# Expert choice of a top-2 mixture: 13 VectorE operations instead of 26, the rest on GpSimd

**Profile.** The page is one execution under the profiler, slowest core; times in us unless marked ns, Lnnn a source line. Parts: engine busy times, 40 slices in busy tenths (PEclk is TensorE's granted clock), DMA queues, the critical chain, the costliest instruction groups (busy, mean ns, idle before and its releaser), DMA issues. The chain is left out here.

```text
span 2252.5 us, 53329 instructions
## 1 busy us (share of the span) xinstructions
PE 2106.4 (94%) x16914; PEld 1175.1 (52%) x16914; DVE 1841.2 (82%) x4370; ACT 1528.6 (68%) x3169; POOL 1048.7 (47%) x1650
## 2 busy tenths in 40 slices
PE   5999999999999999999999999999969999899996
PEld 2333333334333333334333333333339999899996
DVE  6899999999999999999999999999925445345664
ACT  1777777777777777777777777777646566466552
POOL 3204454454445455454445455444246577455542
PEclk7999999999999999999999999999989999999997
DMA  5223323132323323232323323223162223222586
GB/s 127 48 44 63 60 58 76 36 71 45 69 53 72 61 53 74 37 70 51 67 52 68 71 43 74 39 60 57 40 190 70 71 71 86 78 71 71 159 253 178
DMA packets 135695, 171.09 MB, mean 76 GB/s; under 512 B 31568, under 2 KB 101592, under 8 KB 135414
## 3 DMA queue, kind: packets, MB, share of 16 engines
q1 hardware_dynamic: 118582, 134.25, 27.9%
q0 software_dynamic: 16896, 34.12, 4.3%
HBM read 64.86 MB, written 48.87 MB: 50 GB/s over the span
## 5 line engine op out<-in xcount | busy, mean ns | idle before, releaser
L1009 DVE TENSOR_REDUCE sb_m_red<-banks 128x1 f32<-128x512 f32 x2048 | 1318.8, 678 | 85.6 <-PE banks L1531 79.7
L848 ACT ACTIVATE sb_arena_a<-banks 128x512 f32<-128x512 f32 x2048 | 1088.7, 600 | 329.4 <-PE banks L1555 325.7
L1555 PE MATMUL banks<-sb_arena_b 64*128 64x512 f32 x2048 | 788.7, 460 | 21.5 <-DVE sb_res L1068 9.6
L1531 PE MATMUL banks<-sb_arena_b 62*128 62x512 f32 x2048 | 741.9, 448 | 40.4 <-DVE sb_m_red L1009 27.4
L1531 PEld LDWEIGHTS banks<-sb_arena_b 62*128 62x128 f32 x2048 | 340.7, 188 | 571.7 <-DVE sb_m_red L1009 468.5
L1572 PE MATMUL banks<-sb_arena_a,sb_arena_d 128*32 128x512 f32 x4096 | 546.0, 605 | 11.0 <-DVE sb_o_t L1041 9.3
L777 POOL DMA_INDIRECT sorted_rows<-sb_rows,sb_place x256 | 250.8, 980 | 343.3 <-PE banks L1555 325.4
L1555 PEld LDWEIGHTS banks<-sb_arena_b 64*128 64x128 f32 x2048 | 331.6, 185 | 139.5 <-ACT sb_arena_a L848 95.5
L821 POOL DMA_INDIRECT expert_out<-sb_arena_d x272 | 271.6, 999 | 242.6 <-DVE sb_arena_d L1401 178.1
L1685 PE MATMUL banks<-sb_arena_d,sb_arena_c 128*128 128x128 f32 x2176 | 290.4, 277 | 1.2 <-ACT sb_arena_d L954 0.7
L1694 PE MATMUL banks<-sb_arena_c 128*128 128x128 f32 x2176 | 289.0, 276 | 0.0
(11 more groups left out here) (167 smaller groups left out, 1597.4 us busy)
## 6 DMA issues: line engine op xcount, KB each, us to landing
sb_arena_b<-sb_arena_c SPq DMA_DIRECT2D x768, 64.0 KB, 2.3
sb_arena_d<-sorted_rows SPq DMA_DIRECT2D x272, 66.0 KB
sb_x_in<-in_x_dram SPq DMA_DIRECT2D x16, 512.0 KB, 3.9
sb_res<-in_x_dram SPq DMA_DIRECT2D x16, 512.0 KB, 3.6
sb_x_all<-sb_res SPq DMA_DIRECT2D x16, 512.0 KB, 3.1
expert_out<-sb_arena_d POOLq DMA_INDIRECT x272
sorted_rows<-sb_rows,sb_place POOLq DMA_INDIRECT x256
sb_arena_a<-in_L_ffn_w_dram SPq DMA_DIRECT2D x4, 1024.0 KB, 7.4
```

Source lines behind the costliest of these rows:

```text
L848: nc.scalar.activation(probs[:, u % PRING, :], front("score", b, u), ACT.Exp, scale=SCALE).then_inc(exp_done, 1)
L1009: nc.vector.tensor_reduce(out=m_red[:, s % 2, at:at + 1], in_=ps_max[:, m % MRING, :], axis=AX.X, op=ALU.max).then_inc(max_taken, 1)
L1531: nc.tensor.matmul(ps_max[:, m % MRING, :], qs[rows_of, g, l, half * HALF + t * P:half * HALF + (t + 1) * P], ks[rows_of, g, l, kh * HALF: ...
L1555: nc.tensor.matmul(to, ks[rows_of, g, l, i * P:(i + 1) * P], qs[rows_of, g, l, half * HALF:(half + 1) * HALF], start=True, stop=True).then ...
```

**Old kernel.**

- median of 3 runs: 2254.86 us
- the profiled execution: 2254.34 us, span 2252.5 us, granted clock 0.981
- TensorE matmul (PE) busy: 2106.4 us, 94%
- VectorE (DVE) busy: 1841.2 us, 82%
- ScalarE (ACT) busy: 1528.6 us, 68%
- GpSimd (POOL) busy: 1048.7 us, 47%
- weight load (PEld) busy: 1175.1 us, 52%

**Task.**

```python
x = x + conv_ref(_ln_c(x), Wq, Wk, Wv, Wproj, bproj)        # softmax attention per image, + bias
t = to_tokens(x)                                            # (16, 1024, 128)
t = t + ffn_ref(_ln_t(t), w_gating, w1, w2)
...
raw_gates = softmax(einsum('bnd,de->bne', x, w_gating), axis=-1)
gate_1 = max(raw_gates, axis=-1)
index_1 = argmax(raw_gates, axis=-1)
mask_1 = one_hot(index_1, e)
gates_without_top1 = raw_gates * (1.0 - mask_1)
gate_2 = max(gates_without_top1, axis=-1)
index_2 = argmax(gates_without_top1, axis=-1)
mask_2 = one_hot(index_2, e)
denom = gate_1 + gate_2 + EPS
gate_1, gate_2 = gate_1 / denom, gate_2 / denom
...
pos1 = cumsum_exclusive(mask_1, axis=-2) * mask_1           # place in the expert's list, capacity 256
pos2 = (cumsum_exclusive(mask_2, axis=-2) + mask_1_count) * mask_2
```

**Modification.** The three operations before the exponential become one on VectorE (the maximum) and two on GpSimd (scaling and shifting the logits). The first expert is found from the shifted logits and needs no exponential; the second from the exponentials with the first masked out; the softmax's division is dropped as an operation of its own (the reciprocal of the sum is the first gate, and the second is its product with the second largest exponential). Two mask-and-multiply pairs are fused in one operation. Tie handling's product, the corrected masks, the cast to bf16 and the gates' sum go to GpSimd. The bias is added in eight pieces of 128 columns, and the residual waits for the half that it reads. The slots move: logits' maximum at unit 46, choice from 54, exponential at 50, reciprocal at 76, counts at 78, x's transposes at 3 and 11, and the rows of maxima (MSLOT) from unit 24 of each stage, which has no weighing, to unit 26, behind the weighing of that unit.

```diff
@@ -26,7 +26,7 @@
 LEAD = 45
-MSLOT = 24
+MSLOT = 26
 FRONT, MRING = 3, 4
...
@@ -75,7 +75,7 @@
 QUARTER = E // 4
-ROUTE_A, ROUTE_B = 23, 30
+CHOICES, ROUTE_B = 8, 30
...
@@ -94,9 +94,9 @@
-XT_AT, QK_AT, V_AT = (1, 5), (33, 41, 44, 48), (62, 66)
-OUT_AT, TOK_AT, LOGITS_AT, COUNT_AT, ROWS_AT = (14, 18), (20, 22), 36, 77, (74, 82)
-GATE_AT, CHOOSE_AT = 38, 44
+XT_AT, QK_AT, V_AT = (3, 11), (33, 41, 44, 48), (62, 66)
+OUT_AT, TOK_AT, LOGITS_AT, COUNT_AT, ROWS_AT = (14, 18), (20, 22), 36, 78, (74, 82)
+TOP_AT, FIRST_AT, GATE_EXP_AT, RECIP_AT = 46, 54, 50, 76
 assert SLOTS % MRING == 0
@@ -328,9 +328,16 @@
         lg_scaled = sem("lg_scaled")
+        top_found = sem("top_found")
+        choices = sem("choices")
+        second_tied = sem("second_tied")
+        second_ranked = sem("second_ranked")
+        second_chosen = sem("second_chosen")
+        mask_steps = sem("mask_steps")
+        gates_summed = sem("gates_summed")
+        gate_recips = sem("gate_recips")
         gate_shifted = sem("gate_shifted")
         gate_exp = sem("gate_exp")
-        route_a = sem("route_a")
         masks_ready = sem("masks_ready")
...
@@ -659,9 +666,9 @@
                 wait_apart(gp, gp_passed, res_loaded, 16 * (b + 1))
-                r3 = res[:, :].rearrange("p (j c) -> p j c", j=TB)
-                nc.gpsimd.tensor_tensor(out=r3, in0=r3, in1=bias[:, :].unsqueeze(1).to_broadcast([P, TB, C]),
-                                        op=ALU.add).then_inc(res_ready, 1)
+                for j in range(TB):
+                    nc.gpsimd.tensor_tensor(out=res[:, j * C:(j + 1) * C], in0=res[:, j * C:(j + 1) * C], in1=bias[:, :],
+                                            op=ALU.add).then_inc(res_ready, 1)
...
@@ -683,6 +690,50 @@
+            def wide(t):
+                return t.unsqueeze(2).to_broadcast([P, TB, E])
+            def scale_logits(b):
+                wait_apart(gp, gp_passed, lg_taken, b + 1)
+                nc.gpsimd.tensor_tensor(out=gat[:, :, :], in0=gat[:, :, :], in1=wide(rstd[:, 1, :]),
+                                        op=ALU.mult).then_inc(lg_scaled, 1)
+            def shift_logits(b):
+                wait_apart(gp, gp_passed, top_found, b + 1)
+                nc.gpsimd.tensor_tensor(out=gat[:, :, :], in0=gat[:, :, :], in1=wide(small[:, 0, :]),
+                                        op=ALU.subtract).then_inc(gate_shifted, 1)
+            def rank_second(b):
+                wait_apart(gp, gp_passed, second_tied, b + 1)
+                nc.gpsimd.tensor_tensor(out=tmp2[:, :, :], in0=tmp2[:, :, :], in1=e_rev[:, :, :],
+                                        op=ALU.mult).then_inc(second_ranked, 1)
+            def finish_masks(b):
+                m1, m2, m2s = (masks[:, :, i, :] for i in range(3))
+                wait_apart(gp, gp_passed, second_chosen, b + 1)
+                nc.gpsimd.tensor_copy(m2s, m2).then_inc(mask_steps, 1)
+                nc.gpsimd.tensor_tensor(out=small[:, 6, :], in0=m1[:, :, 0], in1=m2[:, :, 0],
+                                        op=ALU.mult).then_inc(mask_steps, 1)
+                wait_apart(gp, gp_passed, mask_steps, 4 * b + 2)
+                nc.gpsimd.tensor_tensor(out=m2s[:, :, 0], in0=m2[:, :, 0], in1=small[:, 6, :],
+                                        op=ALU.subtract).then_inc(mask_steps, 1)
+                nc.gpsimd.tensor_tensor(out=m2s[:, :, 1], in0=m2[:, :, 1], in1=small[:, 6, :],
+                                        op=ALU.add).then_inc(mask_steps, 1)
+                wait_apart(gp, gp_passed, mask_steps, 4 * b + 4)
+                nc.gpsimd.tensor_copy(masks_b[:, :, :], masks[:, :, :, :].rearrange(
+                    "p j m e -> p j (m e)")).then_inc(masks_ready, 1)
+                wait_apart(gp, gp_passed, choices, CHOICES * (b + 1))
+                nc.gpsimd.tensor_tensor(out=small[:, 4, :], in0=small[:, 2, :], in1=small[:, 3, :],
+                                        op=ALU.mult).then_inc(gates_summed, 1)
+                wait_apart(gp, gp_passed, gates_summed, 3 * b + 1)
+                nc.gpsimd.tensor_tensor(out=small[:, 7, :], in0=small[:, 3, :], in1=small[:, 4, :],
+                                        op=ALU.add).then_inc(gates_summed, 1)
+                wait_apart(gp, gp_passed, gates_summed, 3 * b + 2)
+                nc.gpsimd.tensor_scalar(small[:, 7, :], small[:, 7, :], GATE_EPS, None,
+                                        ALU.add).then_inc(gates_summed, 1)
...
@@ -701,7 +752,7 @@
-                wait_apart(gp, gp_passed, route_a, ROUTE_A * (b + 1))
+                wait_apart(gp, gp_passed, gate_recips, b + 1)
...
@@ -798,9 +849,15 @@
                         pass
+                for i in range(4):
+                    if not last:
+                        split_qk(b + 1, i)
+                    if not first and i < 2:
+                        (scale_logits, shift_logits)[i](b - 1)
+                if not first:
+                    rank_second(b - 1)
+                    finish_masks(b - 1)
                 if not last:
-                    for i in range(4):
-                        split_qk(b + 1, i)
                     place_v(b + 1, 0)
...
@@ -829,6 +886,14 @@
                     next(normed, None)
+                if i == 16:
+                    scale_logits(B - 1)
+                if i == 21:
+                    shift_logits(B - 1)
+                if i == 37:
+                    rank_second(B - 1)
+                if i == 43:
+                    finish_masks(B - 1)
                 if 54 <= i < 85:
...
@@ -890,7 +955,7 @@
                 wait(act, lg_psum, b + 1)
-                wait(act, route_a, ROUTE_A * b)
+                wait(act, second_tied, b)
                 nc.scalar.activation(gat[:, :, :], front("logits", b)[:, 0:TB * E].rearrange("p (j e) -> p j e", j=TB),
...
@@ -934,7 +999,7 @@
                             copy_counts(b - 1)
-                        if u == GATE_AT + 4:
+                        if u == GATE_EXP_AT:
                             gate_exponentials(b - 1)
...
@@ -979,7 +1044,7 @@
                     copy_logits(B - 1)
-                if i == 22:
+                if i == 24:
                     gate_exponentials(B - 1)
...
@@ -1064,115 +1129,67 @@
                 wait(dve, pj_psum, 2 * b + half + 1)
-                wait(dve, res_ready, b + 1)
+                wait(dve, res_ready, TB * b + TB // 2 * (half + 1))
                 nc.vector.tensor_tensor(out=x1[:, cols], in0=front("out", b, half), in1=res[:, cols],
...
-            def choose(b):
+            def top_logit(b):
+                wait(dve, lg_scaled, b + 1)
+                nc.vector.tensor_reduce(out=small[:, 0, :], in_=gat[:, :, :], axis=AX.X, op=ALU.max).then_inc(top_found, 1)
+            def choose_experts(b):
...
                 def step(inst):
-                    inst.then_inc(route_a, 1)
+                    inst.then_inc(choices, 1)
                     count[0] += 1
...
-                    wait(dve, route_a, ROUTE_A * b + count[0])
-                m1, m2, m2s = (masks[:, :, i, :] for i in range(3))
-                wait(dve, lg_taken, b + 1)
-                wait(dve, ln2_scale, 3 * (b + 1))
-                nc.vector.tensor_tensor(out=gat[:, :, :], in0=gat[:, :, :], in1=wide(rstd[:, 1, :]),
-                                        op=ALU.mult).then_inc(lg_scaled, 1)
-                yield
-                wait(dve, lg_scaled, b + 1)
-                step(nc.vector.tensor_reduce(out=small[:, 0, :], in_=gat[:, :, :], axis=AX.X, op=ALU.max))
-                yield
-                after()
-                nc.vector.tensor_tensor(out=gat[:, :, :], in0=gat[:, :, :], in1=wide(small[:, 0, :]),
-                                        op=ALU.subtract).then_inc(gate_shifted, 1)
-                yield
-            def choose_experts(b):
-                count = [1]
-                def step(inst):
-                    inst.then_inc(route_a, 1)
-                    count[0] += 1
-                def after():
-                    wait(dve, route_a, ROUTE_A * b + count[0])
-                m1, m2, m2s = (masks[:, :, i, :] for i in range(3))
+                    wait(dve, choices, CHOICES * b + count[0])
+                m1, m2 = masks[:, :, 0, :], masks[:, :, 1, :]
+                wait(dve, gate_shifted, b + 1)
+                step(nc.vector.scalar_tensor_tensor(out=tmp2[:, :, :], in0=gat[:, :, :], scalar=0.0, in1=e_rev[:, :, :],
+                                                    op0=ALU.is_ge, op1=ALU.mult))
+                yield
+                after()
+                step(nc.vector.tensor_reduce(out=small[:, 5, :], in_=tmp2[:, :, :], axis=AX.X, op=ALU.max))
+                yield
+                after()
+                step(nc.vector.tensor_tensor(out=m1, in0=tmp2[:, :, :], in1=wide(small[:, 5, :]), op=ALU.is_equal))
+                yield
                 wait(dve, gate_exp, b + 1)
...
                 after()
-                step(nc.vector.reciprocal(small[:, 2, :], small[:, 1, :]))
```

(96 more changed lines are left out.)

**Estimate beforehand.** The prediction took VectorE and TensorE to bind during the images, at 100.6 us each. From 2254.9 us it took 30 us for the choice and added 26 us for the later row: about 2251 us, range 2225 to 2280.

**Outcome.** Change in run time: -0.17%.

The changed kernel takes 2251.69 us (median of 20 runs, 2250.15 to 2254.51), the kernel before in the same runs 2255.25 us (20 runs, 2251.5 to 2260.23). The ratio is 0.9983, 95% interval 0.9976 to 0.999: faster by 3.6 us.

The account below looks back on a forecast made before the run.

Parts of the forecast that it names:

- Both engines near their limit, TensorE right behind VectorE: During the images two engines bind at 100.6 us each; in 1000 us VectorE idles 49 us before its maxima, TensorE some 45.
- Work off VectorE, 5.2 us an image: In the choice of experts, VectorE's operations fall from 8.3 us an image to some 3.1 us, so 5.2 us go.
- The gain, 2 us an image and 30 us in all: In the choice's stretch, 1.5 us of TensorE idle time won plus perhaps 0.5 us knock-on, for each of 15 images.
- The later row, 26 us: Row of maxima starts about 1.8 us later; its DMAs delay score matmuls, costing 1.5 to 2 us an image.
- The strongest way to the other side, about 2290 us: Row's wait exposed in all four stages of every image, 1.2 us each, with at most 1.5 us won by the choice.
- GpSimd has room: GpSimd can take about 4 us of small operations and 1.5 us for the bias in pieces.

**Why the prediction was right, and which of its terms were too large.**

The forecast was 2251 us, a gain of 30 us from taking work off VectorE against a loss of 26 us from starting the rows of maxima two units later. Measured: 2251.69 us, 3.6 us under the kernel before. That the two halves are opposite and nearly equal was right. That the total came out to a microsecond was luck: both halves were about twice what they are, and the two errors cancel. The gain of 0.17% also lies inside "within 0.2%", which was given 0.21, and not in "faster", which was given 0.43.

**Main cause.** Two changes nearly cancel. With the row of maxima put back at unit 24 and all else as changed, the kernel took 2238.87 us: the rest of the change is worth 16.8 us, and the row's later place costs 12.8 us of it. Put into the kernel before by itself, the same move made 2271.32 us of 2255.63, a loss of 15.7 us. Of the 16.8 us, the new choice of experts with the bias in pieces gives 13.9 us and the new units of x's transposes 3.0 us.

**Both engines near their limit, TensorE right behind VectorE: right.** With three quarters of the value projection left out, 1.3 us of TensorE's busy time in the choice's stretch of each image, the changed kernel won 16.8 us (2234.93 us) and the kernel before nothing (2254.94 us against 2255.63). Part of that contrast is a lower granted clock in six images of the kernel before (0.59 over 4 us in one of them), so the stretch is the better measure: it shortened by 1.22 us of 26.32 in the changed kernel and by 0.21 us of 26.98 in the kernel before. VectorE set this stretch before the change and TensorE sets it after. TensorE's idle time was put at some 45 us in 1000 us; it is 48 us.

**Work off VectorE, 5.2 us an image: too large.** The durations were right, 8.3 us of operations before and 3.2 us after (twelve of them, as the prediction says, and not 13 as the title does). But VectorE's busy time fell by 32 us in 1000 us, 3.2 us an image. An operation between two maxima overlaps with both in the records: in the kernel before a reduction of 0.27 us starts at 802.45, and the maximum behind it at 802.64, 0.19 us later.

```profile
802.45 0.27 DVE L1124 TENSOR_REDUCE sb_small<-sb_gat 128x8 f32<-128x128 f32 x1
802.64 0.67 DVE L1009 TENSOR_REDUCE sb_m_red<-banks 128x1 f32<-128x512 f32 x1
```

**The gain, 2 us an image and 30 us in all: the term that was mis-sized.** It was read from TensorE's idle time in windows of the stretch, 1.5 us, and rounded up for knock-on effects. The idle time did go, but the stretch took only 0.66 us less (26.32 us where it took 26.98): in one image TensorE's idle time fell by 1.11 us and its busy time rose by 0.45 us with the same 207 matmuls. Fourteen images at 0.66 us are 9.2 us. The last image gave 3.8 us in one stretch (26.29 to 22.48 us), which the prediction had not seen: there is no work for a next image in it, VectorE sets the pace, and 14 of its operations fell away, as did a product drawn out to 2.25 us beside GpSimd's bias, with the low clock that followed; which of these gives how much is not shown. With the choice and the bias in pieces alone the kernel took 2241.83 us, 13.9 us under the kernel before. The new slots of x's transposes, which the prediction left out, bring 3.0 us.

Fewer operations are not all of this gain. In the kernel before, products on VectorE are drawn out beside GpSimd's subtractions, one of them to 1.10 us where it takes 0.28 us by itself. With three quarters of the value projection left out, one image met them at another moment: with the same 26 operations the three products most drawn out took 0.96 us together where they took 2.65 us in the next image, and the stretch took 25.35 us where it took 26.78 us. The new choice has fewer operations and runs behind those subtractions, and no run separates the two.

**The later row, 26 us: right in its sign and in one of its two places, wrong in its mechanism and twice too large.** The step said that the row starts about 1.8 us later, so that its two DMAs land 1.2 us too late for the score matmul of the next stage, there and about as much at the start of an image. They are issued 1.2 us later (835.39 us where it was 834.20). TensorE's wait for them is 6.7 us in 14 images where it was 6.2 us, and the stretch at the start of an image, from unit 100 to unit 4, takes 22.67 us with the late row and 22.63 us with the row put back. The wait that came is one step further: SyncE issues in the order of its list, three moves of the next image's stacks stand behind the row's DMAs, and the maxima's matmul at unit 99 waits 0.48 us for the last of them. With these moves issued ahead of the row, and the row still late, the kernel took 2243.59 us, 8.1 us less than the changed kernel. The remaining 4.7 us of the row's cost are not explained by a run.

**The strongest way to the other side, about 2290 us: summed wrongly.** A wait of 1.2 us in all four stages of 15 images is 72 us, and 1.5 us won in each is 22.5 us: 2254.9 + 72 - 22.5 is 2304 us, above the top of the range at 2280. It didn't come about: the new wait stands in one of four stages.

**GpSimd has room: right.** It got busier by 41 us in 1000 us, and none of TensorE's larger waits is for it.

**What to carry to other kernels.**

When an operation feeds a DMA that an engine issues from an ordered list, ask what stands behind that DMA in the list: moving the operation later delays those transfers too, and it may be one of them that an engine needs first. Where two engines are both some 95% busy, take the gain from the length of a repeated stretch between two fixed instructions, not from busy or idle time; a test that takes work off the other engine tells which of the two sets the stretch, if it is read from the stretch and not from the total. A change that mixes a relief with new slots should be timed with each slot put back: here one constant hid three quarters of the gain.

**What the runs showed of the hardware.**

A product on VectorE with two inputs in SBUF, which takes 0.27 or 0.28 us in eight of 16 images, took 2247 ns while GpSimd added the bias over 1024 columns (2.35 us), and ended 0.15 us behind it. Another, L1119, took 1104 ns by its median; the one at 800.82 us ran beside a GpSimd subtraction of 1.27 us. In the changed kernel the twelve operations, at their new units, take 187 to 283 ns. The Trainium skill, "SBUF — State Buffer", section "SBUF: two separate sides", calls the pair of ports that the two engines share exclusive and held for a whole instruction; the 2247 ns agree. It isn't always VectorE that takes longer: one product that started 0.02 us behind such a subtraction took 0.28 us, and the subtraction took 1.43 us where it takes 1.28.

Less work for TensorE made the kernel before slower in some images. With three quarters of the value projection left out, the granted clock fell to 0.59 for 4 us, after 4 us in which TensorE had been busy for 3.04, in a stretch that then took 24.3 us. Six of 14 such stretches were that long, all with a lower granted clock. The other eight took 22.8 us at 1.00, one of them after 4 us in which TensorE had been busy for 3.06: the same idle time does not bring the lower clock each time, and what decides is not shown.
